# Alternating quarters of a feature table with sort columns, and evicting each quarter in the same loop pass, in a two-layer graph network kernel

## The diff under test

TensorE makes the table in single quarters, with two sort columns between them, and turns h after three of the columns that follow the aggregation. ScalarE evicts the quarters of bucket b - 1 at the end of pass b, each ahead of the two steps of its place in the order; the copies at the start and in the middle of the next pass are gone. It also makes 3 steps, not 6, between `deviation1` and `next_h`.

```diff
--- before.py
+++ after.py
@@ -933,23 +933,22 @@
 
             for b in range(NB):
                 c = b * CB
-                if b >= 2:
-                    copy_xt(b - 2, 0, 2)
                 weigh(b)
                 steps(c, c + 4)
-                if b >= 2:
-                    copy_xt(b - 2, 2, 4)
                 if b >= 1:
                     deviation1(b - 1)
-                steps(c + 4, c + S)
+                steps(c + 4, c + 7)
                 if b >= 1:
                     next_h(b - 1)
                     copy_hT1(b - 1)
-                steps(c + S, c + CB)
+                steps(c + 7, c + 10)
+                for n in range(4):
+                    if b >= 1:
+                        copy_xt(b - 1, n, n + 1)
+                    if n < 3:
+                        steps(c + 10 + 2 * n, c + 12 + 2 * n)
             b = NB - 1
-            copy_xt(b - 1, 0, 2)
             deviation1(b)
-            copy_xt(b - 1, 2, 4)
             next_h(b)
             copy_hT1(b)
             copy_xt(b, 0, 4)
@@ -1137,16 +1136,15 @@
                     last = T_.transpose(bank[4][:, j * P:(j + 1) * P], hn[:, b % 2, j * P:(j + 1) * P], ident[:, :])
                 last.then_inc(s_hT1, 1)
 
-            def layer1_table(b):
+            def layer1_table(b, c):
                 pe.wait_ge(s_hT1c, b + 1)
-                for c in range(4):
-                    if b * 4 + c >= 2:
-                        pe.wait_ge(s_xtc, b * 4 + c - 1)
-                    for q in range(2):
-                        for j in range(2):
-                            last = T_.matmul(bank[XB[c % 2]][:, q * D:(q + 1) * D], hT[:, b % 2, j, :], w1s[:, j, 2 * c + q, :],
-                                             start=(j == 0), stop=(j == 1))
-                    last.then_inc(s_xt, 1)
+                if b * 4 + c >= 2:
+                    pe.wait_ge(s_xtc, b * 4 + c - 1)
+                for q in range(2):
+                    for j in range(2):
+                        last = T_.matmul(bank[XB[c % 2]][:, q * D:(q + 1) * D], hT[:, b % 2, j, :], w1s[:, j, 2 * c + q, :],
+                                         start=(j == 0), stop=(j == 1))
+                last.then_inc(s_xt, 1)
 
             open_sums(6)
             pe.wait_ge(s_sdm, 1)
@@ -1158,17 +1156,24 @@
                 aggregate(b)
                 if b + 1 < NB:
                     scores(b + 1)
+                for t in range(c + 4, c + 7):
+                    sort_column(1, 6, t, t % S)
                 if b >= 1:
                     turn_h1(b - 1)
-                for t in range(c + 4, c + CB):
+                for t in range(c + 7, c + 10):
                     sort_column(1, 6, t, t % S)
                 if b == 1:
                     pe.wait_ge(s_w1, 32)
-                if b >= 1:
-                    layer1_table(b - 1)
+                for n in range(4):
+                    if b >= 1:
+                        layer1_table(b - 1, n)
+                    if n < 3:
+                        for t in range(c + 10 + 2 * n, c + 12 + 2 * n):
+                            sort_column(1, 6, t, t % S)
             close_sums(6, 1)
             turn_h1(NB - 1)
-            layer1_table(NB - 1)
+            for n in range(4):
+                layer1_table(NB - 1, n)
 
 
             pe.wait_ge(s_sorted1, 1)
```

## What the kernel has to compute

```python
h = jnp.maximum(_layernorm(x, axis=-1), 0.0)
x = x + _L0_gnn_ref(h, L0_gnn_W, L0_gnn_attn, src, dst)   # softmax over the edges of a node, weighted sum of z[src]
h = jnp.maximum(_layernorm(x, axis=-1), 0.0)
# _L1_gnn_ref(h, [src, dst], edge_type, weight, bias):
xt = jnp.einsum('ni,rio->rno', h, weight)                 # the second table: 8 rows of 256 for each node
messages = xt[edge_type, dst]
out = jax.ops.segment_sum(messages, src, num_segments=num_nodes)
x = x + jax.nn.relu(out + bias)
```

## The kernel as it stood

| what | before |
|---|---|
| median time (3 runs, 1231.33 to 1232.67) | 1232.14 us |
| profiled execution: time, span | 1230.86 us, 1229.1 us |
| TensorE matmul busy | 916.9 us (75%) |
| VectorE busy | 766.5 us (62%) |
| ScalarE busy | 409.2 us (33%) |
| GpSimd busy | 802.8 us (65%) |
| chain that ended last | GpSimd 51%, TensorE 19%, issue 18%, VectorE 5% |

### Profiler output for the unedited kernel

One profiled execution on the slowest core, in us unless ns is written; L12 is line 12 of the kernel. 1 busy time (PEld: TensorE's weight loads), 2 busy tenths in 40 slices (PEclk: granted clock), 3 DMA queues, 4 the chain that ended last, 5 costly groups with the idle time before them and its releaser, 6 DMA issues.

```text
span 1229.1 us, 14559 instructions
## 1 busy us (share of the span) xinstructions
PE 916.9 (75%) x4181; PEld 660.6 (54%) x4181; DVE 766.5 (62%) x2001; ACT 409.2 (33%) x777; POOL 802.8 (65%) x849
## 2 busy tenths in 40 slices
PE   3987689999999999999998355655555555565552
PEld 3652367777777777777776233433333334343331
DVE  6425888888889888888875344444444444444434
ACT  0740456766767576666766200000000000000000
POOL 0237277777777777777730677777777777777770
PEclk9975789999999999999999777788787787868775
DMA  5234446565656556565531333333333333333345
GB/s 157 76 125 110 156 120 194 168 205 161 211 164 192 181 170 202 159 211 163 184 92 69 115 105 105 106 103 107 103 106 104 105 105 104 107 105 105 105 96 130
DMA packets 61603, 165.41 MB, mean 135 GB/s; under 512 B 15998, under 2 KB 28382, under 8 KB 58310
## 3 DMA queue, kind: packets, MB, share of 16 engines
q0 software_dynamic: 40192, 111.24, 32.5%
q1 hardware_dynamic: 21349, 53.43, 12.6%
HBM read 131.71 MB, written 33.30 MB: 134 GB/s over the span
## 4 chain that ended last, share of the span: by engine, by line
POOL 51%; PE 19%; issue 18%; DVE 5%; DMA 3%; ACT 2%; DVEq 0%; POOLq 0%; ACTq 0%
POOL G L409 28%; POOL G L398 23%; PE bank L1129 5%; PE bank L1147 4%; PE bank L1184 3%; DMA G<-xt_table,idx 3%; PE bank L1046 3%; PE bank L1034 1%; PE bank L1035 1%; ACT hn L863 1%; PE bank L1002 1%; DVE scratch L729 1%; DVE stats L573 1%; PE bank L1010 1%; PE bank L974 1%
## 5 line engine op out<-in xcount | busy, mean ns | idle before, releaser
L409 POOL DMA_INDIRECT G<-xt_table,idx x416 | 393.3, 945 | 179.1 <-issue 122.2
L398 POOL DMA_INDIRECT G<-z_table,idx x416 | 399.5, 960 | 151.9 <-issue 128.7
L1184 PE MATMUL bank<-G,scratch 128*128 128x256 f32 x832 | 298.5, 521 | 237.5 <-DMA G<-xt_table,idx 233.0
L1184 PEld LDWEIGHTS bank<-G,scratch 128*128 128x128 f32 x832 | 204.7, 258 | 331.0 <-issue 216.3
L832 DVE TENSOR_TENSOR U<-U,bank 128x256 f32 x416 | 175.2, 421 | 293.1 <-PE bank L1184 271.9
L854 ACT ACTIVATE Hs<-step,nphi 125x417 f16<-125x417 f16 x400 | 220.8, 632 | 8.9 <-PE bank L1046 8.9
L546 DVE TENSOR_SCALAR Ls<-iota,plo,dig 125x128 f16<-125x128 f16 x800 | 187.5, 328 | 35.3 <-PE bank L1046 35.3
L1129 PE MATMUL bank<-G,scratch 128*128 128x260 f32 x832 | 191.9, 390 | 10.5 <-DVE G L764 10.3
L1129 PEld LDWEIGHTS bank<-G,scratch 128*128 128x128 f32 x832 | 159.6, 194 | 41.6 <-issue 16.1
L1147 PE MATMUL bank<-U,hT 128*128 128x256 f32 x800 | 176.9, 379 | 0.5 <-ACT hT L925 0.5
L1147 PEld LDWEIGHTS bank<-U,hT 128*128 128x128 f32 x800 | 151.5, 190 | 22.1 <-ACT hT L925 0.7
(11 more groups left out here) (191 smaller groups left out, 409.8 us busy)
## 6 DMA issues: line engine op xcount, KB each, us to landing
xt_table<-U SPq DMA_DIRECT2D x25, 1024.0 KB, 5.0
rows<-lof_rows SPq DMA_DIRECT2D x24, 544.0 KB, 6.7
G<-z_table,idx POOLq DMA_INDIRECT x416
G<-xt_table,idx POOLq DMA_INDIRECT x416, 2.7
z_table<-U SPq DMA_DIRECT2D x25, 132.0 KB, 1.7
xs<-in_x_dram SPq DMA_DIRECT2D x4, 768.0 KB, 8.4
out_dram<-xs SPq DMA_DIRECT2D x4, 640.0 KB
U<-in_L_gnn_weight_dram SPq DMA_DIRECT2D x2, 1024.0 KB, 6.6
```

Source lines behind the costliest of these rows:

```text
L398: pool.indirect_dma_start(G[:, b % 2 * T + k, :], None, z_table, bass.IndirectOffsetOnAxis(ap=idx0[:, q:q + 1], axis=0),).then_inc(s_g[b % ...
L409: pool.indirect_dma_start(G[:, t % (RB * K), 0:D], None, xt_table, bass.IndirectOffsetOnAxis(ap=idx1[:, t:t + 1], axis=0),).then_inc(s_g1[ ...
L1184: T_.matmul(bank[k % AB][:, 0:D], O[:, s * K + k, :], G[:, s * K + k, 0:D], start=True, stop=True).then_inc(s_agg1, 1)
```

## A guess before measuring

The prediction took TensorE to bound the loop, gathers close behind. Losses of 4.5, 1.4 and 3.5 us made 9.4 us a pass, 225 us in 24 passes; with some 20 us for the clock, it expected 1475 us (1415 to 1535).

## Timing with the edit

Run time went up by 20.4%.

| what | before | after |
|---|---|---|
| median time | 1231.19 us (1230.12 to 1232.67) | 1483.43 us (1479.24 to 1484.52) |
| ratio after / before | | 1.204, 95% interval 1.2021 to 1.206 |
| span of the profiled execution | 1229.1 us | 1481.7 us |
| TensorE matmul busy | 916.9 us (75%) | 983.4 us (66%) |
| ScalarE busy | 409.2 us | 414.9 us |

A forecast was written before the change was run, and what follows sets the result against it.

The forecast's parts named there:

- about 20 us for the clock: TensorE's granted clock in the loop, 1.00 before: a partial fall as TensorE is busy about 70%, some 20 us added.
- Behind the first three quarters of the table: TensorE waits for ScalarE's copy and two steps after each quarter: 1.5 us lost three times, 4.5 us a pass.
- Behind the turn of h: Only three columns, not six, lie ready while hT is copied; three steps follow the copy: 1.4 us lost.
- At the end of a pass: Exponentials come after the fourth quarter's copy, then table load and steps: 5.0 us against 1.5, 3.5 us lost.
- The step that missed: Loop before the change: bound by TensorE at 20.9 us a pass, gathers close behind at 21.4, leaning on two buckets' lead.

## Afterwards

### Why the prediction was right, and the step of it that missed

**The main cause.** The change makes the kernel 252 us slower because ScalarE, which runs its instructions in order, loses its lead over TensorE. Copies that wait for TensorE now stand directly ahead of the steps that TensorE needs next, so the two engines take turns. With TensorE's new order kept and ScalarE's old order put back, the kernel took 1226.7 us against 1230.8 before the change and 1483.4 after it.

**The sum, place by place.** The forecast was 1475 us (1415 to 1535), from waits added in each of 24 passes at three places, and about 20 us for the clock.

- Behind the first three quarters of the table: 4.5 us a pass, 108 us, was forecast. With the two columns of each gap made ahead of the copy the kernel took 1364.9 us, so this place cost 118.5 us. The trace after has three waits of 1.3 to 1.4 us a pass, and two columns take 1.04 us, against 0.87 with the steps made ahead. This term was too small.
- Behind the turn of h: 1.4 us a pass, 34 us, was forecast. With six steps, not three, made ahead of the copy of the turned h it took 1446.8 us: 36.6 us.
- At the end of a pass: 3.5 us, 84 us in all, plus the 20 for the clock. With the last quarter copied in the next pass it took 1387.1 us: 96.3 us, the clock's share included. A pass took 28.00 us there, against 31.00 after the change where the clock was kept, so the wait itself is worth 3.0 us a pass, 72 us. This term was too large.

The forecast came within 10 us of the 1483.4 measured in part because these two errors, some 10 us too little and 12 too much, cancel.

**The clock, right in kind.** The forecast added some 20 us for a partial fall. The granted clock was 1.00 in the loop before and 0.96 from 300 to 600 us after. The fall comes at the end of the wait of 3.02 us at the end of a pass, or up to 2 us behind it: the aggregation that follows then takes 7.8 to 9.3 us against 7.6. With the last quarter copied in the next pass, which removes that wait, the clock was 1.00; with either of the shorter waits removed and this one kept it was 0.94. Passes after the change that kept their clock took 31.00 us, and the mean is 32.03, so the fall costs about 1.0 us a pass, an estimate of 25 us in all. The two levels are 1.2 and 2.4 GHz: a column's matmul took 555 ns at the lower one and 337 in the median. The Trainium skill, in "TensorE: Matmul & The Clock Gate" (Part 1: The HAM clock gate), says that the chip halves this clock when the engine idles and gives it back under load; the trace agrees, with 0.94 to 0.96 where the long wait stays and 1.00 where it goes.

**The step that missed: what paced the loop before.** The forecast said that TensorE bound the loop, at 20.9 us a pass, with the gathers behind it on a lead. From one copy of hT to the next the pass before was 21.40 us, and seventeen gathers take 17 x 1.26 = 21.4 us; the logits waited 19.0 us for gathered rows between 296 and 609 us:

```profile
L752 DVE TENSOR_TENSOR lg<-G,bank 128x136 f32<-128x136 f32 x15 | 4.4, 295 | 19.0 <-DMA G<-z_table,idx 19.0
```

GpSimd set the pace there, TensorE almost level with it: passes in which TensorE waited for nothing took 21.00 us. Counting whole tables in a window whose ends cut a pass gave the 20.9. It didn't hurt the result much: the added waits are far larger than the 0.4 us of slack that this left TensorE. After the change GpSimd waited 255.2 us for TensorE, in 23 waits, so the pace had passed to TensorE and ScalarE:

```profile
L398 POOL DMA_INDIRECT G<-z_table,idx x416 | 397.2, 955 | 377.6 <-PE bank L1128 255.2
```

**The order of ScalarE is strict.** In the pass from 491.6 to 523.7 us after the change the logits of the next bucket were ready at 495.0 us, and the exponentials began at 510.25, behind four copies and three pairs of steps; VectorE stood 10.62 us for them. The Trainium skill, in "TensorE: Matmul & The Clock Gate" (Architectural detail), calls the queues of ScalarE and VectorE strictly first in, first out, and the trace agrees: an instruction that was ready 15 us ahead did not pass those that waited.

**The table load.** ScalarE loads a function table ahead of the exponentials at the end of each pass. It costs 1.30 us on this chain, from 508.95 to the exponential at 510.25. The Trainium skill, in "ScalarE: Activation LUTs" (What ACT_TABLE_LOAD costs), gives 1.28 us for the load and a drain that brings a switch to 2.66 us. The load agrees; the drain doesn't show here, as the next activation starts 0.02 us after the load ends, and the measurement decides. By that figure the pass end would be 1.4 us longer, an estimate of 33 us in all.

**What stays open.** With ScalarE in its old order the kernel is 4 us faster than before the change (ratio 0.9958, 0.9942 to 0.9975). Its first gather of layer 1 starts at 678.0 us against 681.7. TensorE waits for h at the turn for 0.8 us in place of 3.0 over the last passes. Three columns now lie between the aggregation and the turn. That is 2.2 of the 3.7 us; no run took it alone, and the rest isn't explained.

### What to carry to other kernels

When a change alternates pieces of work on one engine and their evictions on another, write down for the evicting engine what it makes next, and who needs it. A copy that waits for engine A must not stand directly ahead of something that engine A needs at once; put at least as many finished pieces between them as the copy and its latency last, as two steps made ahead of each copy did here for 118 us. Read the order of both engines side by side: the order of TensorE was harmless, that of ScalarE cost a fifth of the time.

### What the runs showed of the hardware

- In these runs the fall of the clock went with one wait of 3.02 us a pass and not with the busy share. TensorE busy for 81% with waits up to 1.4 us kept 1.00 (the last quarter copied in the next pass); busy for 85% with that wait it had 0.94 (two steps made ahead of each quarter's copy).
- Whether it fell differed from pass to pass of the same kernel, with the same wait of 3.02 us: passes of 31.00, 32.0 and 32.7 us stand in one trace, with windows at 1.00 and at 0.95.
- From a quarter's end to the next column on TensorE the hand-over through ScalarE takes 1.37 us, of which the copy is 0.59 and the step 0.55; the hand-overs themselves are some 0.2 us.
